# A decoder layer on eight cores: the order of work between the scan and the experts, and score maxima by halves

## The edit

- ScalarE copies the gate `gg` ahead of both tiles of y; it stood between them. The weight copies 11 and 12 stand between the two key copies, 11 having stood ahead of both and 12, with 13, behind the masked values; 13 now opens the last group.
- TensorE runs the beta product ahead of the second transpose of y and both key products; the first key product moves from behind the first transpose of y to between output product 0 and output product 1.
- VectorE makes `base` ahead of gate 1.
- The scores are products of 256 keys, each with a wait and a semaphore of its own, into banks 4 and 5 for tile 0 and banks 2 and 3 for tile 1. The maxima are taken by halves and joined in the instruction that makes the bias.
- The last norm of tile 0 is finished before the moments of tile 1 are taken; expert 1's first half moves ahead of the transpose of tile 1; one filler product fewer stands ahead of it, and the fillers inside the attention go to another bank.

```diff
--- before.py
+++ after.py
@@ -179,7 +179,7 @@
         VV = sb("VV", [P, MK, C])
         x1T = sb("x1T", [C, S])
         x1Tb = sb("x1Tb", [C, S])
-        nmax = sb("nmax", [P, NK])
+        nmax = sb("nmax", [P, NK, 2])
         nbias = sb("nbias", [P, NK])
         psums = sb("psums", [P, NK])
         rsum = sb("rsum", [P, NK])
@@ -265,6 +265,11 @@
 
             return bank[0 if e == DEPTH else (2, 3, 4, 1)[e % DEPTH]]
 
+        def attended(i):
+
+            o = (4, 2)[i] * 512
+            return ps[:, o:o + 2 * 512].rearrange("p (b n) -> p b n", b=2)[:, :, 0:S]
+
         def scores(j):
 
             o = (1 - j % 2) * 2 * 512
@@ -473,16 +478,17 @@
             act.wait_ge(lv_last, 1)
             a.activation(at2[:], bank[6][:, 0:S].rearrange("p (n t) -> p n t", n=NH), ACT.Copy).then_inc(at_act, 1)
 
+            act.wait_ge(g_pe, 1)
+            a.activation(gg[:], bank[7][:, 0:S], ACT.Copy).then_inc(g_done, 1)
             for k in range(NK):
                 act.wait_ge(y_pe, k + 1)
                 a.activation(y[:, k], bank[Y[k]][:, 0:C], ACT.Copy).then_inc(y_done, 1)
-                if k == 0:
-                    act.wait_ge(g_pe, 1)
-                    a.activation(gg[:], bank[7][:, 0:S], ACT.Copy).then_inc(g_done, 1)
-            high(10, 12)
+            high(10, 11)
             for k in range(2):
                 act.wait_ge(kk_pe, k + 1)
                 a.activation(KK[:, k * S:(k + 1) * S], bank[6][:, k * S:(k + 1) * S], ACT.Copy, scale=SCALE_QK).then_inc(kk_done, 1)
+                if k == 0:
+                    high(11, 13)
             for k in range(NK):
                 act.wait_ge(x1T_pe, k + 1)
                 a.activation(x1T[:, tile(k)], bank[k][:, 0:P], ACT.Copy).then_inc(x1T_done, 1)
@@ -497,19 +503,18 @@
 
             for k in range(NK):
                 masked_values(k)
-            high(12, 14)
 
 
             for i in range(NK):
                 act.wait_ge(nb_done, i + 1)
-                a.activation(pr[:, i, :], bank[4 + i], ACT.Exp, bias=nbias[:, i:i + 1], scale=rstd[:, LN_X + i:LN_X + i + 1],
+                a.activation(pr[:, i, :].rearrange("p (b n) -> p b n", b=2), attended(i), ACT.Exp, bias=nbias[:, i:i + 1], scale=rstd[:, LN_X + i:LN_X + i + 1],
                              accum_out=psums[:, i:i + 1]).then_inc(ex_done, 1)
             for k in range(NK, MK):
                 masked_values(k)
             for i in range(NK):
                 act.wait_ge(t0_pe, 2 * i + 1)
                 a.activation(t0[:, i, 0:2, :].rearrange("p k n -> p (k n)"), bank[2 * i][:, 0:S], ACT.Copy).then_inc(t0_act, 1)
-            high(14, EX)
+            high(13, EX)
 
             for h in range(NK):
                 act.wait_ge(xf_pe, h + 1)
@@ -699,22 +704,25 @@
                 v.scalar_tensor_tensor(x1[:, k], bank[OT[k][1]][:, 0:C], grs[:, k * NH + 1:k * NH + 2], part[:, k],
                                        ALU.mult, ALU.add).then_inc(x1_done, 1)
 
-            for k in range(NK):
-                head_moments(k)
-                gate(k)
+            head_moments(0)
+            gate(0)
+            head_moments(1)
             dve.wait_ge(ob_pe, 1)
             v.tensor_tensor(base[:], xnat, bank[7][:, 0:S].rearrange("p (k c) -> p k c", k=NK), ALU.add).then_inc(base_done, 1)
+            gate(1)
             dve.wait_ge(base_done, 1)
             for k in range(NK):
                 residual(k)
             dve.wait_ge(x1_done, NK)
             moments(LN_X, NK, lambda t: x1[:, t, :])
             for i in range(NK):
-                dve.wait_ge(s_pe, i + 1)
-                v.tensor_reduce(nmax[:, i:i + 1], bank[4 + i], X, ALU.max, negate=True).then_inc(mx_done, 1)
-                dve.wait_ge(mx_done, i + 1)
+                for h in range(2):
+                    dve.wait_ge(s_pe, 2 * i + h + 1)
+                    v.tensor_reduce(nmax[:, i, h:h + 1], attended(i)[:, h], X, ALU.max, negate=True).then_inc(mx_done, 1)
+                dve.wait_ge(mx_done, 2 * i + 2)
                 dve.wait_ge(ln_rstd, 4)
-                v.tensor_tensor(nbias[:, i:i + 1], nmax[:, i:i + 1], rstd[:, LN_X + i:LN_X + i + 1], ALU.mult).then_inc(nb_done, 1)
+                v.scalar_tensor_tensor(nbias[:, i:i + 1], nmax[:, i, 0:1], nmax[:, i, 1:2], rstd[:, LN_X + i:LN_X + i + 1],
+                                       ALU.min, ALU.mult).then_inc(nb_done, 1)
             for i in range(NK):
                 dve.wait_ge(ex_done, i + 1)
                 v.reciprocal(rsum[:, i:i + 1], psums[:, i:i + 1]).then_inc(rs_done, 1)
@@ -728,10 +736,11 @@
             for h in range(NK):
                 dve.wait_ge(fin_pe, h + 1)
                 moments(LN_F + h, 1, lambda t: final(h))
-            for h in range(NK):
-                normed(4 + h, LN_F + h, 1, lambda t: final(h))
-            for h in range(NK):
-                v.tensor_copy(xtok[:, h], final(h)).then_inc(x2_done, 1)
+                if h == 0:
+                    normed(4, LN_F, 1, lambda t: final(0))
+            v.tensor_copy(xtok[:, 0], final(0)).then_inc(x2_done, 1)
+            normed(5, LN_F + 1, 1, lambda t: final(1))
+            v.tensor_copy(xtok[:, 1], final(1)).then_inc(x2_done, 1)
 
             dve.wait_ge(xf_done, NK)
             v.tensor_copy(xfh[:], xfT[:]).then_inc(xf_split, 1)
@@ -1047,18 +1056,19 @@
                 t.transpose(bank[k][:, 0:P], y[:, k, :], ident).then_inc(yT_pe, 1)
 
             yT(0)
-            keys(0).then_inc(kk_pe, 1)
-            yT(1)
             pe.wait_ge(g_done, 1)
             pe.wait_ge(wo_scaled, 2)
             for k in range(NK):
                 last = t.matmul(bank[7][:, tile(k)], gg[:, tile(k)], WoTb[:], start=True, stop=True)
             last.then_inc(ob_pe, 1)
+            yT(1)
             for k in range(NK):
                 pe.wait_ge(z_done, k + 1)
                 for n in range(NH):
                     last = t.matmul(bank[OT[k][n]][:, 0:C], z[head(n), tile(k)], WoTg[head(n)], start=True, stop=True)
                 last.then_inc(wo_pe, 1)
+                if k == 0:
+                    keys(0).then_inc(kk_pe, 1)
             pe.wait_ge(kk_done, 1)
             keys(1).then_inc(kk_pe, 1)
 
@@ -1074,17 +1084,18 @@
                 if k == 0:
                     pe.wait_ge(base_done, 1)
                     values(range(NK))
-            pe.wait_ge(kk_done, 2)
             for i in range(NK):
                 pe.wait_ge(x1T_done, i + 1)
-                t.matmul(bank[4 + i], x1T[:, tile(i)], KK[:], start=True, stop=True).then_inc(s_pe, 1)
+                for h in range(2):
+                    pe.wait_ge(kk_done, h + 1)
+                    t.matmul(attended(i)[:, h], x1T[:, tile(i)], KK[:, h * S:(h + 1) * S], start=True, stop=True).then_inc(s_pe, 1)
             pe.wait_ge(vv_done, NK)
             values(range(NK, MK))
 
             pe.wait_ge(x1Tb_done, 1)
             for h in range(NK):
                 if h == 1:
-                    warm(4, 3)
+                    warm(4, 1)
                     pe.wait_ge(ex_done, 1)
                 t.matmul(bank[FIN[h]][:, 0:C], x1Tb[:].rearrange("p (j h) -> p h j", h=NK)[:, h, :], ident, start=True, stop=False)
 
@@ -1110,17 +1121,17 @@
                     last = t.matmul(b[:, m * S + h * P:m * S + (h + 1) * P], wffn[:, e, m * C:(m + 1) * C], xfT[:, tile(h)], start=True, stop=True)
                 return last
 
-            warm(5, 3)
+            warm(4, 3)
             for h in range(NK):
                 pe.wait_ge(ln_xn, LN_X + h + 1)
                 t.transpose(bank[h][:, 0:P], xn[:, LN_F + h, :], ident).then_inc(xf_pe, 1)
                 if h == 0:
                     pe.wait_ge(xf_done, 1)
                     pe.wait_ge(d_w[0], 16)
-                    gate_up_whole(0, 0)
+                    for e in range(WHOLE - 1):
+                        gate_up_whole(e, 0)
             pe.wait_ge(x2_done, NK)
-            for e in range(1, WHOLE):
-                gate_up_whole(e, 0)
+            gate_up_whole(WHOLE - 1, 0)
             pe.wait_ge(xf_done, NK)
             for h in range(NK):
                 last = t.matmul(bank[7][:, h * E:(h + 1) * E], xfT[:, tile(h)], W["rT"], start=True, stop=True)
```

## The computation

```python
# x: (8, 256, 128), one sequence for each core; ctx: (8, 512, 128)
x = x + attn(layernorm(x))            # RWKV-6 time mixing
x = x + xattn(layernorm(x), ctx, mask)
x = x + ffn(layernorm(x))
...
# end of attn, per head of 64
yn = (yh - mean) / sqrt(var + 1e-05 * N)
yn = yn.reshape(B, T, C) * gamma + beta
return yn * g @ Wo.T
...
# xattn: one head of 128, 512 keys
q, k, v = x @ wq.T, ctx @ wk.T, ctx @ wv.T
attn = softmax(q @ k.T * SCALE)
attn = where(attn_mask == 0, 0.0, attn)
out = attn @ v                        # (B, N, C)
out = swapaxes(out, 1, 2).reshape(B, N, C) @ proj_w + proj_b
...
# ffn: 16 routed experts (4 a token) and a shared one of width 256
topk_idx, tw = _route(x, router_w, bias)
y = einsum('etf,efd->etd', silu(x @ gate_w) * (x @ up_w), down_w)
return einsum('etd,te->td', y, combine) + shared(x)
```

## The kernel as it stood

| what | us |
|---|---|
| median of 3 runs (lowest, highest) | 66.93 (63.84, 67.01) |
| the profiled execution's own time | 63.74 |
| its span, slowest core (fastest core) | 62.0 (61.7) |
| TensorE products busy | 56.4 (91%) |
| TensorE weight loads busy | 47.1 (76%) |
| VectorE busy | 44.9 (72%) |
| ScalarE busy | 36.0 (58%) |
| GpSimd busy | 27.1 (44%) |
| share of TensorE in the chain that ended last | 80% |

### One profiled run, no edit

One profiled execution on the slowest core, in us unless ns is written; L12 is line 12 of the kernel. 1 busy time (PEld: TensorE's weight loads), 2 busy tenths in 40 slices (PEclk: granted clock), 3 DMA queues, 4 the chain that ended last, 5 costly groups with the idle time before them and its releaser, 6 DMA issues.

```text
span 62.0 us, 1306 instructions; the slowest of 8 cores (61.7 to 62.0 us)
## 1 busy us (share of the span) xinstructions
PE 56.4 (91%) x390; PEld 47.1 (76%) x390; DVE 44.9 (72%) x173; ACT 36.0 (58%) x110; POOL 27.1 (44%) x56
## 2 busy tenths in 40 slices
PE   3993799999999999999999979999999999999930
PEld 1232797866895869755699839999999999999820
DVE  3357973388999973886955475699999985858950
ACT  4341689998039985747996411595335857573200
POOL 5607400008768682898009640000003999894000
PEclk9999999999999999999999999999999999999999
DMA  0796979999999700000000000000000000000002
GB/s 0 205 249 131 281 190 292 298 300 321 303 321 339 280 9 5 0 0 0 5 0 0 0 0 11 0 0 0 0 0 0 0 5 11 0 0 0 0 0 85
DMA packets 2023, 5.64 MB, mean 91 GB/s; under 512 B 224, under 2 KB 736, under 8 KB 2016
## 3 DMA queue, kind: packets, MB, share of 16 engines
q1 hardware_dynamic: 2016, 5.56, 30.4%
HBM read 5.43 MB, written 0.13 MB: 90 GB/s over the span
## 4 chain that ended last, share of the span: by engine, by line
PE 80%; DVE 6%; DMA 5%; POOL 2%; issue 1%; ACT 0%; DVEq 0%; POOLq 0%
PE ps L1153 13%; PE ps L987 8%; PE ps L1143 6%; PE ps L1142 6%; PE ps L1141 6%; DMA first<-in_first 5%; PE ps L1110 5%; PE ps L912 3%; PE ps L1094 3%; PE ps L1102 3%; PE ps L1080 3%; PE ps L949 3%; PE ps L1068 1%; DVE stats L546 1%; PE ps L1033 1%
## 5 line engine op out<-in xcount | busy, mean ns | idle before, releaser
L366 POOL TENSOR_TENSOR wl<-wffn,wh 128x256 fp32r<-128x256 f32 x15 | 10.6, 742 | 14.0 <-DVE r_tw L837 11.0
L1153 PE MATMUL ps<-wffn,aa 128*128 128x128 f32 x72 | 10.5, 276 | 0.0
L531 ACT ACTIVATE sg<-ps 128x256 f32<-128x256 f32 x16 | 5.9, 385 | 7.1 <-PE ps L1143 7.0
L1141 PE MATMUL ps<-xfh,wh 128*128 128x256 f32 x30 | 9.6, 319 | 0.0
L1153 PEld LDWEIGHTS ps<-wffn,aa 128*128 128x128 f32 x72 | 9.3, 192 | 0.2 <-DVE aa L858 0.2
L1143 PE MATMUL ps<-xfh,wl 128*128 128x256 f32 x30 | 8.5, 285 | 0.0
L1142 PE MATMUL ps<-xfl,wh 128*128 128x256 f32 x30 | 8.5, 283 | 0.0
L858 DVE TENSOR_TENSOR aa<-sg,ps 128x256 f32<-128x256 f32 (+1 forms) x17 | 6.7, 400 | 1.4 <-PE ps L1153 0.7
L912 PE MATMUL ps<-junk 128*128 128x512 bf16 x19 | 6.0, 463 | 1.0 <-DVE junk L565 1.0
L875 DVE SCALAR_TENSOR_TENSOR xtok<-ps,r_tw,xtok 128x128 f32<-128x128 f32 x20 | 6.1, 346 | 0.8 <-PE ps L1153 0.8
L1141 PEld LDWEIGHTS ps<-xfh,wh 128*128 128x128 f32 x30 | 5.8, 192 | 0.0
(11 more groups left out here) (198 smaller groups left out, 125.0 us busy)
## 6 DMA issues: line engine op xcount, KB each, us to landing
wffn<-in_wffn SPq DMA_DIRECT2D x6, 576.0 KB, 11.4
proj<-in_proj SPq DMA_DIRECT2D x1, 384.0 KB, 5.2
post<-in_post SPq DMA_DIRECT2D x1, 352.0 KB, 6.3
gproj<-in_gproj SPq DMA_DIRECT2D x1, 280.0 KB, 4.4
ctxT<-in_ctxT SPq DMA_DIRECT2D x1, 256.0 KB, 6.4
early<-in_early SPq DMA_DIRECT2D x1, 208.0 KB, 2.8
first<-in_first SPq DMA_DIRECT2D x1, 199.5 KB, 3.0
ints<-in_ints SPq DMA_DIRECT2D x1, 168.0 KB, 3.5
```

Source lines behind the costliest of these rows:

```text
L366: g.tensor_tensor(wl[:, e - WHOLE], wffn[:, e, 0:2 * C], wh[:, e - WHOLE].bitcast(F32), ALU.subtract).then_inc(wl_done, 1)
L531: a.activation(sg[:, e % DEPTH, :], gate, ACT.Silu).then_inc(sg_done, 1)
L1141: t.matmul(dst, hi, xfh[:], start=True, stop=False)
L1153: last = t.matmul(y_at(e, h), aa[:, e % DEPTH, tile(h)], wffn[:, e, 2 * C:3 * C], start=e <= E, stop=e != E)
```

## Expected

TensorE was taken to bound the chain behind the scores and the experts. Scores 0.1 us sooner plus 0.2 us behind the attention made 0.3 us, from 66.93 to 66.6 us; range 63.3 to 66.9 us.

## Measured

The kernel now needs 0.64% more time.

| | before | after |
|---|---|---|
| median of 7 runs, us | 64.09 (63.84 to 67.01) | 64.51 (64.20 to 67.48) |
| ratio of the comparison | | 1.0064, interval 1.0044 to 1.0085 |
| profiled execution: time, span of the slowest core | 63.74, 62.0 | 64.52, 62.8 |
| spans of the eight cores | 61.7 to 62.0 | 61.8 to 62.8 |

The forecast was 0.3 us less; the kernel got 0.4 us slower (0.0064 of 64.09 us). Executions of either kernel sometimes come out 1.5 to 3 us longer, as the highest times show, and the ratio leaves those out.

What follows compares the result with a forecast made beforehand.

Steps and rivals of the forecast that it cites:

- The scores then start about 0.1 us sooner: Ahead of the attention: scores start about 0.1 us sooner than 28.26 us, the first transposed copy ending near 28.1 us.
- Base and x1 sooner: Ahead of the scores: base follows the second head moments at about 25.66 us, before 25.96; x1 comes some 0.13 us sooner.
- The rival named beforehand: Weight copies on ScalarE delay the key copy and transposed copies by 0.5 us, giving 67.2 us; no chance of its own.
- The maxima by halves are lost: In the attention: halves take about 0.27 us off the 0.69 us reduce, mostly lost because four fillers still hold TensorE.
- One filler fewer gives 0.22 us: Behind the attention: one filler fewer, 0.22 us; the first normalised tile also comes about 0.13 us sooner.
- the second tile's delay is covered: In the last norm: second tile comes 0.5 us later, covered by a second expert's products (0.45 us) placed before it.

## Review

### Why the prediction was wrong

**The main cause.** A key product that had to wait was put ahead of the transpose that the rest waits for. The change put key product 0 behind output product 0, which starts it 1.90 us behind the first copy of y instead of 0.81 us. Key product 1 has to wait for the copy of product 0, and it stands ahead of the first transpose of x1 in TensorE's list. So x1's tile 0, ready 0.38 us sooner, was transposed 0.24 us later. With the first part of the change alone (gate copy, beta product, key products, base and weight copies) the kernel had a loss of the same size: ratio 1.0064 (1.0031 to 1.0097), its end 0.36 us later behind y, where the whole change ends 0.39 us later. With only key product 1 put behind that transpose, and the copies in that order, the end came back by 0.37 us, from 38.44 to 38.07 us, where the kernel before has 38.05 us; key product 0 still started at 1.90 us, so its late start costs next to nothing (0.02 us at the end) once the transpose no longer stands behind product 1. That move reordered two lists at once, TensorE's and, for the copy of x1's first transpose and the second key copy, ScalarE's; the two were not tried apart. The Trainium skill (PSUM — Partial Sum Buffer, section Engine vs sequencer instructions) says that matrix products start and complete in program order; the trace agrees: the transpose started 0.54 us behind key product 1 (27.97 against 27.43 us), though its input had been ready before either (26.94 + 0.35 = 27.29 us).

**"The scores then start about 0.1 us sooner": this step failed.** They start 0.24 us later (4.42 against 4.18 us behind y). The forecast moved the second key copy by some 0.16 us, for the two weight copies on ScalarE, and had the first transposed copy end near 28.1 us, 4.18 us behind y. The second key copy came 0.49 us later (3.81 against 3.32 us), and the transposed copy ended at 4.09 + 0.28 = 4.37 us. What was put at nothing is the path through TensorE: key product 1 waits for the copy of product 0, and the transpose waits behind key product 1. A key product appeared in the forecast with 0.45 us alone, its pace in a dense run of products, as the time that the beta product gains; a copy that waits for one pays more. In the kernel after 0.74 us pass from the start of key product 0 (26.26 us) to the start of its copy (27.00 us), and 0.74 us again from product 1 (27.43) to its copy (28.17). The trace of before had it already: product 1 at 26.50 us, its copy at 27.24 us. The Trainium skill (TensorE: Matmul & The Clock Gate, section Step-by-step: what each phase is for) says that the drain of one product is hidden by the next one in a stream, while an isolated one pays it; 0.74 us against 0.45 us in these rows goes the same way, though the rows don't part the drain from the hand-over. And the scores' start was taken from the chain of waits, 28.26 us, where the timeline shows 28.10 us: the chain counts a product from the end of the one before it, so 0.16 us of the supposed gain was never there.

**Base and x1 sooner: right in direction, mis-sized by tile.** Base starts 0.34 us sooner behind y. x1's tile 0 is done 0.38 us sooner and tile 1 0.08 us sooner; the forecast had 0.13 us for both. It all ended in front of the blocked transpose. Even with that transpose freed nothing was gained over the kernel before: the scores start 4.17 against 4.18 us behind y. TensorE then works without a gap through key product 1 (27.12 us), the values (27.59), the transpose of tile 1 (28.03) and the scores (28.14), and that second transpose starts 4.06 us behind y against 4.01 us. The sooner tile 0 could not pass what still stood between the two transposes.

**The rival named beforehand, ScalarE's weight copies delaying the key copy: wrong mechanism.** The second key copy did come late (3.81 against 3.32 us behind y), but ScalarE stood idle for 0.18 us ahead of it. With the two weight copies moved ahead of both key copies, everything from the first score product (4.42 us) to the end (38.41 against 38.44 us) stayed where it was.

**The maxima by halves are lost: right.** With the halves alone the ratio was 0.998 (0.9919 to 1.0041) and the end moved by 0.01 us; the bias was ready 0.24 us sooner, where the forecast took 0.27 us off. The reason given, the fillers on TensorE, is not the first thing in the way. With the halves alone, the exponential waits for two weight copies on ScalarE. With the key product moved behind the transpose, the exponential starts 0.27 us sooner than before (5.95 against 6.22 us), and the first product with the projection weights only 0.05 us sooner (7.67 against 7.72 us). That the four filler products hold TensorE in that stretch is read from the chain; a kernel with fewer of them wasn't tried.

**One filler fewer gives 0.22 us, and the second tile's delay is covered: both wrong.** With the last norm's part alone the first transpose of that norm came 0.11 us sooner, about what the forecast gave to the norm's order by itself (0.13 us), so the filler brought nothing on top. In the timeline of before the normalised tile is ready at 36.27 us (35.90 + 0.37) and the transpose starts at 36.35 us, when the fillers were counted as lasting to 36.51 us; its weight load had waited for that tile and not for the fillers:

```profile
36.32 0.14 PEld L1116 LDWEIGHTS ps<-eye,xn 128*128 128x128 f32 x1 [0.31 <-DVE xn L562]
```

The second tile's copy came 0.36 us later (14.31 against 13.95 us behind y), and the second expert's products didn't cover it: the router's product waited for that copy and started where it did before (14.64 us). Starting from a halt, it let the next product follow after 0.47 us, where it took 0.37 us in the run of products before. So the first two-part expert came 0.09 us later. The forecast counted 0.2 us of gain here; the part alone costs 0.09 us in the traces, too little for the times to show (ratio 1.0003, 0.9961 to 1.0046).

**The sum.** At the first expert in two parts, where the starts of all cores agree within 0.02 us, the three parts alone cost 0.35 us, nothing and 0.09 us, together 0.44 us; the whole change costs 0.36 us there (16.71 against 16.35 us). So they are nearly but not quite additive: the halves let the first score product pass the late second key copy (4.42 against 4.51 us). Where the rest of the difference goes was not followed. The forecast of 66.6 us was also tied to a median of 66.93 us over three executions, where seven give 64.09 us; that 66.6 us lies far above the measured 64.51 us is due to that, and only its ratio, 0.3 us less, can be held against the result.

### What to carry to other kernels

Before an operation is moved later in an engine's list, follow what it feeds all the way: here a product, its copy and a second product in the same bank made a chain that reached the transpose 0.74 + 0.43 + 0.54 = 1.71 us behind the first product's start (26.26 to 27.97 us), and it stood ahead of the one transpose that the change had made ready sooner. Count such hand-overs from start to start, 0.74 us here, and not with a product's pace in a stream, 0.45 us, and compare starts from the timeline with starts from the timeline. Where a list is worked through in order, as TensorE's was here, a product whose input comes late is better put behind the one that others wait for: that alone was worth 0.37 us of 64 us in this kernel.

### What the runs showed of the hardware that was not expected

In the execution with the weight copies moved, core 0 lost about 3 us between 6 and 14 us, while its neighbour did the same work with the same list. The lines are the timeline of TensorE on core 0 and then on core 1 (the first product with the scan's projection weights):

```profile
12.46 1.06 PE L963 MATMUL ps<-xT,proj 128*128 128x256 f32 x2
13.32 0.83 PE L964 MATMUL ps<-xT,proj 128*128 128x256 f32 x2
```

```profile
9.63 0.59 PE L963 MATMUL ps<-xT,proj 128*128 128x256 f32 x2
10.07 0.59 PE L964 MATMUL ps<-xT,proj 128*128 128x256 f32 x2
```

The pair of 256-column products takes 13.32 - 12.46 = 0.86 us on core 0 and 10.07 - 9.63 = 0.44 us on core 1, half the pace. Yet the granted clock is 1.00 in the stretch of the pair on core 0 (12 to 14 us), and from 5 to 10 us on both cores (busy time by stretch: PE, PEld, DVE, ACT, POOL, each with its count, then the granted clock; core 0 first, then core 1):

```profile
5.00:10.00 5.00, 4.67 (x21) 4.03 (x21) 3.55 (x14) 2.12 (x8) 1.54 (x3) 1.00 0.86 198
```

```profile
5.00:10.00 5.00, 4.54 (x30) 3.73 (x30) 3.75 (x15) 3.17 (x12) 1.34 (x2) 1.00 0.96 261
```

21 products against 30 in the same five microseconds, and both recorded at the upper of the two levels (2.4 GHz). So here the granted clock in the records did not show a halved pace, and the durations did. Why that core was slow was not tried.
